# Extremes of attention scores from sums and differences of key pairs, the addition on GpSimd, and TensorE's refill behind its statistics turn

## The chip, the cores and the metric

The kernel runs on one core of one Trainium2 chip. The metric is the device time of one execution in microseconds (us). TensorE does matrix products and transposes, VectorE, ScalarE and GpSimd work elementwise, and SyncE issues transfers. In the profile they are PE (with PEld for its weight loads), DVE, ACT, POOL and SP. PEclk is the granted TensorE clock as a share of full speed: 1.0 is 2.4 GHz, 0.5 is 1.2 GHz.

## The reference

One block of a fused image and text transformer: 8 batches of 164 tokens (36 image patches and 128 text tokens), width 192. Patch embedding, a quantised attention with 12 heads of width 16, then eight routed experts. What matters here is the quantisation of the scores and the row maximum that follows:

```python
def fq_act(x):                      # 8 bits, one scale for the whole tensor
    mn = jnp.minimum(x.min(), 0.0)
    mx = jnp.maximum(x.max(), 0.0)
    scale = jnp.maximum((mx - mn) / 255.0, EPS)
    zp = qmin - jnp.round(mn / scale)
    xq = jnp.clip(jnp.round(x / scale) + zp, qmin, qmax)
    return ((xq - zp) * scale, scale)
...
    attn = jnp.einsum('bhnd,bhmd->bhnm', q, k) * attn_scale
    attn, s_attn = fq_act(attn)
    attn = int_log_softmax(attn, s_attn)     # subtracts the maximum of each row first
    o = jnp.einsum('bhnm,bhmd->bhnd', attn, v)
```

So the largest and the smallest score of the whole tensor must be known before any score can be quantised, and the maximum of every row (12 heads x 1312 tokens) is needed too. q, k and v are integers times one scale by then.

## The kernel before, in words

The 1312 tokens are cut into T = 11 tiles of 128 (the last has 32). Every engine has one program, written out by hand in order; semaphores (`wait_ge`, `then_inc`) join them, and an instruction behind a wait on the same engine waits too. PSUM has eight banks of 512 f32 columns.

The stages around the change, by line:

- **Turning q and k** (PE L484 to L493, DVE L991 to L996, ACT L756 to L765). For each tile PE transposes three blocks of q and three of k (three groups of heads) into PSUM, two buffers each. DVE copies q to `qT` (times a parity mask, so that only the tokens of the right batch meet) and counts `q_ok`; ACT copies k to `kT` in one or two pieces per tile and counts `k_ok`. PE turns tile t only when tile t-2 is copied.
- **First scores** (PE L510 to L521). For a tile of 128 queries the scores of 12 heads lie in four banks, 3 x 164 columns in each; tiles use banks 0 to 3 and 4 to 7 in turn. A tile that crosses a batch border takes 24 products, two that accumulate per head; others take 12. PE writes tile t when DVE has read tile t-2 (`s0_read`).
- **Extremes** (DVE L1002 to L1008). Per tile two reductions read all 1968 columns from PSUM: the row maxima of 12 heads into `rmax`, and one minimum into `ymin`.
- **Refill and statistics turn** (PE L523 to L527). PE computes tile 0's scores anew into banks 0 to 3 (a product with zeros that clears a bank, then `add_scores`), and only then turns DVE's two columns of extremes (`global_stat(2)`, L475 to L480), which DVE awaits.
- **Quantiser and offsets** (DVE L963 to L1052). The scale is made from the turned extremes by a chain of small instructions; then the row offsets `nb`, split into three bf16 parts (`nb_ok`, L1025). PE turns them (L529 to L533), ACT copies them (L769 to L772).
- **Main attention loop**: scores again with the offsets added by a product (`row_maxima`, L499), rounding, exponentials, probabilities, products with v. It reads v from `vmain` and `vrest`, which come over DRAM: ACT casts v (L767, `v_int`), SP stores it and loads it again in 25 transfers (L296 to L307).

ACT's stretch between the last k copy and L770 holds that cast and a table load only; GpSimd's program has nothing between the memsets at the start (L327 to L339) and the additions of a bias at L344.

Of the kernel before, what the change touches and what calls it, by code (L numbers as in the profile page):

```python
# [48 lines left out]
UA = HG  # L49
WARM = (20, 24, 36)  # L50
# [36 lines left out]
def fusion_kernel(nc, x, wlin, blin, txt, wqkv, bqkv, bproj, sww, swb, w1, b1, w2, b2, consts, out):  # L87
    f32, bf16, i16, u16, u32 = (mybir.dt.float32, mybir.dt.bfloat16, mybir.dt.int16, mybir.dt.uint16,
                                mybir.dt.uint32)
# [5 lines left out]
    with ctx:  # L95
# [74 lines left out]
        qT = cut(HG * TOK // 2, bf16).rearrange("p (g n) -> p g n", g=HG)  # L170
        kT = cut(HG * TOK // 2, bf16).rearrange("p (g n) -> p g n", g=HG)
# [25 lines left out]
        qk2 = y.rearrange("p t c -> p (t c)")[:, 0:T * 2 * D].bitcast(bf16).rearrange("p (t k c) -> p t k c", t=T, k=2 * HG)  # L197
        cut(None)
# [38 lines left out]
        def bank(k, n=1):  # L237
            return ps[:, 512 * k:512 * (k + n)]
# [7 lines left out]
        def w2_of(e):  # L246
# [79 lines left out]
        def _(pool):  # L326
# [66 lines left out]
        def scores_view(t, k):  # L393

            if t < T - 1:
                return bank(k, 4).rearrange("p (a c) -> p a c", a=4)[:, :, 0:HG * N]
            return bank(k)[:, 0:HG * N]


        @block.tensor  # L400
        def _(pe):
# [81 lines left out]

            for t in range(T):  # L484
# [42 lines left out]
            global_stat(2)  # L527
# [181 lines left out]
        def _(act):  # L709
# [57 lines left out]
            A(yint.bitcast(bf16)[:, :, 2 * D:], yint[:, :, 2 * D:], ACT.Copy).then_inc(s["v_int"], 1)  # L767
# [117 lines left out]
        def _(dve):  # L885
# [77 lines left out]
            def quantiser(at, mx, mn, kappa=None, kappa255=None):  # L963
# [4 lines left out]
                done(v.tensor_reduce(gcol[:, 1:2], mn, AX.X, ALU.min, negate=True), "g_col")  # L968
# [4 lines left out]
                done(v.tensor_scalar(gred, gred, 0.0, None, ALU.max))  # L973
# [27 lines left out]

            for t in range(T):  # L1002
                dve.wait_ge(s["s0_mm"], t + 1)
                view = scores_view(t, 4 * ((t + 1) % 2))
                full = view.rearrange("p a (g n) -> p a g n", g=HG) if t < T - 1 else view.rearrange("p (g n) -> p g n", g=HG)
                mx = rmax[:, H * t:H * t + units(t)]
# [339 lines left out]
```

## Time and profile before

| | us |
|---|---|
| median of three runs | 399.27 |
| lowest and highest of them | 396.64, 400.45 |
| the profiled execution | 396.4 |
| its span, first to last instruction | 394.6 |

The profile is that of the one profiled execution. A span is divided into busy times of engines; the chain of work that ended last is followed back from the last instruction. Busy time on an engine that is off that chain costs nothing. In a timeline row the first number is the start and the second the length in us, "xN" counts the instructions that are merged into it. In a row of groups the numbers behind the bar are total busy us and mean ns of one.

### The profile page before, as it was taken

What the parts mean: (1) busy time and instruction counts of PE and PEld (TensorE: products, weight loads), DVE (VectorE), ACT (ScalarE), POOL (GpSimd) and SP (SyncE); (2) the same over time, 40 slices, a digit from 0 to 9 for tenths busy, and PEclk for the clock granted to TensorE, in tenths of its full rate; (3) what the DMA queues carried; (4) which work ended last, traced back from release to release, by engine and by line L of the source; (5) the groups of instructions that cost most, each with busy time, mean ns of one, the idle gap of its engine ahead of it and who ended that gap; (6) DMA issues with size and microseconds to landing.
All of it is one profiled execution on the core that took longest, in us unless ns stands there. A gap on an engine that the chain in (4) does not pass through costs nothing.

```text
span 394.6 us, 5014 instructions
## 1 busy us (share of the span) xinstructions
PE 239.8 (61%) x1791; PEld 187.8 (48%) x1791; DVE 272.8 (69%) x740; ACT 165.1 (42%) x261; POOL 42.3 (11%) x54
## 2 busy tenths in 40 slices
PE   7979827433147325665332246476449399999991
PEld 2757515322026225555222244233233389999981
DVE  1779788999955999999999778895983001212211
ACT  1331049000008699999999963034200033222220
POOL 5000000000000000000000003200067001111122
PEclk9989956555555555555555555698558779999996
DMA  8679200310000000000000039940007730000000
GB/s 266 191 215 223 95 0 25 72 6 2 2 0 2 2 0 1 2 0 2 1 0 2 0 72 230 315 183 2 1 20 248 205 98 10 24 10 11 7 13 23
DMA packets 15406, 25.45 MB, mean 64 GB/s; under 512 B 7926, under 2 KB 12681, under 8 KB 14806
## 3 DMA queue, kind: packets, MB, share of 16 engines
q1 hardware_dynamic: 13830, 21.80, 20.1%
q0 software_dynamic: 1440, 2.74, 2.1%
q10 hardware_dynamic: 112, 0.59, 0.5%
q8 instruction: 14, 0.23, 0.3%
q14 instruction: 10, 0.08, 0.1%
HBM read 17.89 MB, written 7.68 MB: 65 GB/s over the span
## 4 chain that ended last, share of the span: by engine, by line
PE 32%; DVE 28%; ACT 22%; issue 8%; DMA 4%; POOL 3%; SPq 0%; DVEq 0%; POOLq 0%; ACTq 0%
PE ps L679 10%; PE ps L691 8%; PE ps L457 6%; DVE ymin L1008 5%; DVE rmax L1007 5%; ACT region L802 5%; ACT region L809 4%; ACT region L792 3%; ACT probsT L825 3%; ACT region L817 3%; POOL slots L350 2%; DMA region<-blin_dram 2%; DVE attn L1247 1%; PE ps L492 1%; PE ps L421 1%
## 5 line engine op out<-in xcount | busy, mean ns | idle before, releaser
L878 ACT ACTIVATE attn<-ps,b_s 128x206 f32<-128x206 f32 x48 | 18.2, 430 | 81.5 <-PE ps L679 81.5
L1092 DVE SCALAR_TENSOR_TENSOR region<-region,sc 128x164 f32<-128x164 f32 x123 | 40.5, 386 | 1.4 <-ACT region L802 1.3
L499 PE MATMUL ps<-sel_b,attn 9*128 9x492 bf16 x41 | 18.9, 586 | 34.9 <-ACT region L792 32.9
L344 POOL TENSOR_TENSOR obuf<-obuf,bproj_b 128x192 f32<-128x192 f32 (+1 forms) x11 | 6.2, 588 | 237.8 <-DVE obuf L1175 237.8
L520 PE MATMUL ps<-attn 32*128 32x164 bf16 (+1 forms) x216 | 13.8, 316 | 25.9 <-DVE ymin L1008 25.6
L1265 DVE COPY attn<-ps 96x412 f32<-96x412 f32 x8 | 4.7, 582 | 34.5 <-PE ps L665 34.5
L679 PE MATMUL ps<-attn,region 96*128 96x206 f32 x144 | 26.1, 337 | 0.0
L409 PE MATMUL ps<-zeros 128*128 128x512 bf16 x80 | 23.9, 471 | 2.5 <-DVE slot L1229 1.3
L1281 DVE TENSOR_TENSOR attn<-ps,region 103x384 f32<-103x384 f32 x8 | 4.5, 558 | 30.1 <-PE ps L691 30.1
L679 PEld LDWEIGHTS ps<-attn,region 96*128 96x128 f32 x144 | 25.2, 189 | 0.0
L506 PE MATMUL ps<-attn 32*128 32x164 bf16 (+1 forms) x216 | 25.1, 338 | 0.0
L457 PE MATMUL ps<-region,xT 96*128 96x288 f32 (+1 forms) x88 | 24.8, 428 | 0.3 <-ACT xT L737 0.3
L691 PE MATMUL ps<-region,attn 128*103 128x192 f32 x144 | 24.4, 326 | 0.7 <-DVE attn L1281 0.7
L520 PEld LDWEIGHTS ps<-attn 32*128 32x128 bf16 (+1 forms) x216 | 10.8, 122 | 28.6 <-issue 28.1
L506 PEld LDWEIGHTS ps<-attn 32*128 32x128 bf16 (+1 forms) x216 | 21.8, 137 | 4.1 <-issue 4.1
L691 PEld LDWEIGHTS ps<-region,attn 128*103 128x103 f32 x144 | 23.1, 169 | 1.0 <-issue 1.0
L1007 DVE TENSOR_REDUCE rmax<-ps 128x12 f32<-128x1968 f32 (+1 forms) x11 | 22.7, 2059 | 0.0
L1008 DVE TENSOR_REDUCE ymin<-ps 128x1 f32<-128x1968 f32 (+1 forms) x11 | 22.6, 2058 | 0.0
L359 POOL DMA_INDIRECT out_dram<-attn,whose x16 | 15.1, 942 | 68.4 <-DVE attn L1284 66.0
L576 PE MATMUL ps<-attn,probsT 108*128 108x96 bf16 (+2 forms) x44 | 7.3, 228 | 24.0 <-DVE obuf L1128 13.8
L802 ACT ACTIVATE region<-region,sc 128x1968 f32<-128x1968 int16 (+1 forms) x11 | 20.1, 1825 | 3.8 <-DVE region L1081 3.8
L770 ACT ACTIVATE attn<-ps 128x128 bf16<-128x128 bf16 x1 | 0.3, 277 | 49.7 <-PE ps L531 49.7
(207 smaller groups left out, 588.9 us busy)
## 6 DMA issues: line engine op xcount, KB each, us to landing
region<-w_dram SPq DMA_DIRECT2D x2, 3456.0 KB, 23.5
slots<-empty SPq DMA_DIRECT2D x1, 2702.0 KB, 15.1
share<-slots SPq DMA_DIRECT2D x8, 337.8 KB, 6.7
w_a<-w_dram SPq DMA_DIRECT2D x2, 1152.0 KB, 18.9
cst<-consts_dram SPq DMA_DIRECT2D x1, 1090.5 KB, 10.4
out_dram<-obuf SPq DMA_DIRECT2D x10, 96.0 KB
share<-x_dram SPq DMA_DIRECT2D x1, 864.0 KB
region<-b_dram SPq DMA_DIRECT2D x1, 768.0 KB, 28.7
```

Source lines behind the costliest of these rows:

```text
L409: mm(bank(5), zeros, zeros.unsqueeze(1).to_broadcast([P, 4, P]), start=True, stop=True)
L457: last = mm(bank(2 + 2 * (t % 3) + a)[0:R, 0:QKV // 2], xT[:, c, P * t:P * t + R], wqkvT[:, c, QKV // 2 * a:QKV // 2 * (a + 1)], start=(c ...
L499: return mm(bank(j)[:, 0:HG * N], nbT[32 * j:32 * j + 3 * HG, P * t:P * (t + 1)], sel_b[32 * j:32 * j + 3 * HG, :], start=start, stop=True ...
L506: last = mm(bank(0 if t == T - 1 else j)[prt, col], qs, k, start=False, stop=True, skip_group_check=True)
L520: last = mm(bank(4 * ((t + 1) % 2) + j)[prt, col], qs, k, start=(k is keys[0]), stop=(k is keys[-1]))
L679: last = mm(bank(2 + 3 * (e % 2) + f // 2)[:, SLOTS * (f % 2):SLOTS * (f % 2 + 1)], w1_of(e)[:, c, P * f:P * (f + 1)], xeT[0:DC, e % 2, c, ...
L691: last = mm(o, hT[:, e % 2, f, HALF * a:HALF * (a + 1)], w2_of(e)[:, f, :], start=(f == 0), stop=(f == FC - 1))
L802: A(bufs["w", t % 2][:, 0:n], bufs["r", t % 2][:, 0:n], ACT.Square, bias=sc[:, 26:27]).then_inc(s["w_ok"], 1)
L878: last = A(hT[:, e % 2, f, :], bank(2 + 3 * (e % 2) + f // 2)[:, SLOTS * (f % 2):SLOTS * (f % 2 + 1)], ACT.Gelu, bias=b1_s[:, e, f:f + 1])
L1007: v.tensor_reduce(mx.rearrange("p (a g) -> p a g", a=4) if t < T - 1 else mx, full, AX.X, ALU.max)
L1008: v.tensor_reduce(ymin[:, t:t + 1], view, AX.XY if t < T - 1 else AX.X, ALU.min).then_inc(s["s0_read"], 1)
L1092: last = v.scalar_tensor_tensor(bufs["e", k][:, ks], bufs["w", k][:, ks], sc[:, 28:29], bufs["pw", k].bitcast(bf16)[:, ks], ALU.add, ALU.mult,
```

## The change

For a key pair a, b (keys n and n + 82 of one batch) DVE makes k_a + k_b and k_a - k_b once, in f16 (`kpair`), in the loop that turns q and k. PE multiplies q with these, so each bank holds 246 sums s = q.a + q.b and 246 differences d = q.a - q.b. Since 2 max(q.a, q.b) = s + |d| and 2 min(q.a, q.b) = s - |d|, ACT writes |d| (`dabs`) and a copy of s (`acopy`) to SBUF; DVE takes the smallest score from s - |d| in one instruction with an accumulator, GpSimd adds s + |d| into `esum`, and DVE takes the row maxima of that. The extremes are twice the scores', so the quantiser halves them. `qT` and `kT` become f16. PE starts the first tile inside the turning loop, at its tile 6 (TQ), and turns the extremes before it refills. ACT's cast of v moves from ahead of the score tiles to behind the second. The diff, cut to its core:

```diff
@@ PE
+            def pair_scores(t):
+                first, R = first_batch(t), rows(t)
+                every = range(first, first + batches(t))
+                pe.wait_ge(s["q_ok"], t + 1 if t == 0 else T)
+                if t == 1:
+                    pe.wait_ge(s["k_ok"], T)
+                pe.wait_ge(s["kpair_ok"], every[-1] // 2 + 1)
+                if t >= 2:
+                    pe.wait_ge(s["s0_low"], t - 1)
+                    pe.wait_ge(s["s0_copy"], t - 1)
+                for g in range(HG):
+                    for j in range(HQ):
...
+                        for c in every:
+                            last = mm(to, qT[rws, g, P * t:P * t + R], kpair[rws, g, c], start=(c == first), stop=(c == every[-1]))
+                last.then_inc(s["s0_mm"], 1)
+
             for t in range(T):
                 R = rows(t)
+                if t == TQ:
+                    pair_scores(0)
                 pe.wait_ge(s["copy_a"], 1 if t < TQ else 2)
...
-            for t in range(T):
...
-                if t >= 2:
-                    pe.wait_ge(s["s0_read"], t - 1)
-                for j, g, prt, col, qs, keys in scores_of(t):
-                    for k in keys:
-                        last = mm(bank(4 * ((t + 1) % 2) + j)[prt, col], qs, k, start=(k is keys[0]), stop=(k is keys[-1]))
-                last.then_inc(s["s0_mm"], 1)
-
-            pe.wait_ge(s["s0_read"], T - 1)
+            for t in range(1, T):
+                pair_scores(t)
+
+            global_stat(2)
+            pe.wait_ge(s["s0_low"], T - 1)
+            pe.wait_ge(s["s0_copy"], T - 1)
             for j in range(HQ):
                 mm(bank(j)[:, 0:HG * N], zeros, sel_b, start=True, stop=True)
                 add_scores(0, j)
-            global_stat(2)
@@ ACT, behind the copies of k
-            A(yint.bitcast(bf16)[:, :, 2 * D:], yint[:, :, 2 * D:], ACT.Copy).then_inc(s["v_int"], 1)
+            for t in range(T):
+                act.wait_ge(s["s0_mm"], t + 1)
+                if t >= 2:
+                    act.wait_ge(s["s0_low"], t - 1)
+                    act.wait_ge(s["s0_sum"], t - 1)
+                A(pairs_in(t, dabs[t % 2]), pairs_view(t, 1), ACT.Abs)
+                A(pairs_in(t, acopy[t % 2]), pairs_view(t, 0), ACT.Copy).then_inc(s["s0_copy"], 1)
+                if t == 1:
+                    A(yint.bitcast(bf16)[:, :, 2 * D:], yint[:, :, 2 * D:], ACT.Copy).then_inc(s["v_int"], 1)
@@ GpSimd, behind its memsets
+            for t in range(T):
+                pool.wait_ge(s["s0_copy"], t + 1)
+                if t >= 2:
+                    pool.wait_ge(s["s0_max"], t - 1)
+                n = units(t) * PAIR
+                pool.tensor_tensor(esum[t % 2][:, 0:n], dabs[t % 2][:, 0:n], acopy[t % 2][:, 0:n], ALU.add).then_inc(s["s0_sum"], 1)
@@ DVE, in the loop that copies q
+                for c in [c for c in range(0, B, 2) if (N * (c + 2) - 1) // P == t]:
+                    dve.wait_ge(s["k_ok"], t + 1)
+                    halves = kT[:, :, N * c:N * (c + 2)].rearrange("p g (b d n) -> p g b d n", b=2, d=2)
+                    v.tensor_tensor(kpair[:, :, c:c + 2, 0, :], halves[:, :, :, 0, :], halves[:, :, :, 1, :], ALU.add)
+                    v.tensor_tensor(kpair[:, :, c:c + 2, 1, :], halves[:, :, :, 0, :], halves[:, :, :, 1, :],
+                                    ALU.subtract).then_inc(s["kpair_ok"], 1)
@@ DVE, the extremes
-            for t in range(T):
-                dve.wait_ge(s["s0_mm"], t + 1)
...
-                v.tensor_reduce(mx.rearrange("p (a g) -> p a g", a=4) if t < T - 1 else mx, full, AX.X, ALU.max)
-                v.tensor_reduce(ymin[:, t:t + 1], view, AX.XY if t < T - 1 else AX.X, ALU.min).then_inc(s["s0_read"], 1)
-            dve.wait_ge(s["s0_read"], T)
-            quantiser(4, rmax, ymin, sc[:, 8:9], sc[:, 9:10])
+            def lowest_score(t):
+                dve.wait_ge(s["s0_copy"], t + 1)
+                if t >= 2:
+                    dve.wait_ge(s["s0_low"], t - 1)
+                v.tensor_tensor_reduce(pairs_in(t, junk[t % 2]), pairs_in(t, dabs[t % 2]), pairs_view(t, 0), 1.0, 0.0, ALU.subtract, ALU.max,
+                                       ymin[:, t:t + 1]).then_inc(s["s0_low"], 1)
+
+            def highest_scores(t):
+                u = units(t)
+                dve.wait_ge(s["s0_sum"], t + 1)
+                v.tensor_reduce(rmax[:, H * t:H * t + u], esum[t % 2][:, 0:u * PAIR].rearrange("p (u n) -> p u n", u=u),
+                                AX.X, ALU.max).then_inc(s["s0_max"], 1)
+
+            for t in range(T):
+                lowest_score(t)
+                if t >= 1:
+                    highest_scores(t - 1)
+            highest_scores(T - 1)
...
+            quantiser(4, rmax, ymin, sc[:, 8:9], sc[:, 9:10], doubled=True)
 
             dve.wait_ge(s["v_zero"], 2)
-            done(v.tensor_scalar(nm, rmax, sc[:, 5:6], MAGIC, ALU.mult, ALU.add))
+            done(v.tensor_scalar(sc[:, 11:12], sc[:, 5:6], 0.5, None, ALU.mult))
+            done(v.tensor_scalar(nm, rmax, sc[:, 11:12], MAGIC, ALU.mult, ALU.add))
```

## Rows read from the trace of the kernel before

**Rows 1.** The page: the span, and TensorE's granted clock in 40 equal slices.
```profile
span 394.6 us, 5014 instructions
...
PEclk9989956555555555555555555698558779999996
```

**Rows 2.** Busy time by stretch: PE, PEld, DVE, ACT, POOL, then PEclk, DMA.
```profile
52.40:65.40 13.00, 7.70 (x78) 6.12 (x78) 11.69 (x19) 10.41 (x21) 0.00 (x0) 0.54 0.00 1
65.45:109.04 43.59, 14.50 (x209) 10.96 (x209) 43.54 (x22) 3.01 (x2) 0.00 (x0) 0.53 0.13 24
```

**Rows 3.** Groups by line and shape in the stretch 65.45 to 109.04.
```profile
L1007 DVE TENSOR_REDUCE rmax<-ps 128x12 f32<-128x1968 f32 x10 | 22.0, 2199 | 0.0
L1008 DVE TENSOR_REDUCE ymin<-ps 128x1 f32<-128x1968 f32 x10 | 22.0, 2198 | 0.0
...
L1007 DVE TENSOR_REDUCE rmax<-ps 128x3 f32<-128x492 f32 x1 | 0.7, 660 | 0.0
```

**Rows 4.** Timeline around the refill, the statistics turn and the offsets.
```profile
107.91 0.59 PE L525 MATMUL ps<-sel_b,zeros 128*128 128x492 bf16 x1 [3.52 <-DVE ymin L1008]
...
109.37 0.17 DVE L968 TENSOR_REDUCE gcol<-ymin 128x1 f32<-128x11 f32 x1
...
112.09 0.69 PE L479 MATMUL ps<-cst,gcol 128*128 128x128 f32 x2
112.89 0.42 DVE L971 TENSOR_REDUCE gred<-ps 128x2 f32<-128x256 f32 x1 [3.36 <-PE ps L479]
...
117.48 0.35 DVE L1025 CAST obuf<-obuf 128x132 bf16<-128x132 f32 x1
...
117.89 1.35 PE L531 MATMUL ps<-ident_b,obuf 128*128 128x128 bf16 x11 [5.11 <-DVE obuf L1025]
```

**Rows 5.** Timeline of the loop that turns q and k, and the cast behind it.
```profile
58.77 6.56 ACT L761 ACTIVATE attn<-ps,cst 128x384 bf16<-128x384 bf16 x18
58.82 6.06 PE L492 MATMUL ps<-ident_b,region 128*128 128x128 bf16 x54 [0.54 <-DVE attn L994]
...
60.24 4.69 DVE L994 TENSOR_TENSOR attn<-ps,cst 128x384 bf16<-128x384 bf16 x8 [0.35 <-PE ps L492]
...
65.21 1.96 ACT L767 ACTIVATE region<-region 128x2112 bf16<-128x2112 int16 x1
```

**Rows 6.** Timeline of PE: a score tile of 24 products and one of 12.
```profile
69.94 1.74 PE L520 MATMUL ps<-attn 32*128 32x164 bf16 x24 [3.39 <-DVE ymin L1008]
...
78.39 0.62 PE L520 MATMUL ps<-attn 32*128 32x164 bf16 x12 [2.49 <-DVE ymin L1008]
```

**Rows 7.** Groups by shape: the nearest instructions to the new ones on DVE and ACT.
```profile
L942 DVE CUSTOM_DVE_ANT_0 region<-ps,region 128x576 f32<-128x576 f32 x10 | 7.5, 754 | 3.7 <-PE ps L457 3.6
...
L1081 DVE TENSOR_TENSOR region<-region 128x492 int16<-128x492 int16 x1 | 0.4, 411 | 0.0
...
L870 ACT ACTIVATE share<-ps 128x512 f32<-128x512 f32 x2 | 1.2, 598 | 2.3 <-PE ps L639 2.3
...
L870 ACT ACTIVATE share<-ps 128x288 f32<-128x288 f32 x1 | 0.4, 412 | 0.1
```

**Rows 8.** Timeline of POOL's memsets and additions, and DVE beside the additions.
```profile
1.07 0.20 POOL L329 MEMSET ones<- 1x128 f32 x1
1.22 0.57 POOL L330 MEMSET region<- 128x576 f32 x1
...
243.73 1.14 POOL L344 TENSOR_TENSOR obuf<-obuf,bproj_b 128x192 f32<-128x192 f32 x2
...
244.00 0.54 DVE L1135 TENSOR_REDUCE ymax<-obuf 128x1 f32<-128x384 f32 x1
244.46 0.54 DVE L1136 TENSOR_REDUCE ymin<-obuf 128x1 f32<-128x384 f32 x1
```

**Rows 9.** Timeline: the loads of v, and the first product that reads them.
```profile
70.71 20.67 SPq L272 DMA_DIRECT2D attn<-v_dram  x25
...
153.30 0.22 PE L576 MATMUL ps<-attn,probsT 108*128 108x48 bf16 x1
```

More of the change, by code:

```diff
@@ L49 @@
 UA = HG
+PAIR = N // 2
 WARM = (20, 24, 36)
@@ L87, in fusion_kernel @@
 def fusion_kernel(nc, x, wlin, blin, txt, wqkv, bqkv, bproj, sww, swb, w1, b1, w2, b2, consts, out):
-    f32, bf16, i16, u16, u32 = (mybir.dt.float32, mybir.dt.bfloat16, mybir.dt.int16, mybir.dt.uint16,
-                                mybir.dt.uint32)
+    f32, bf16, f16, i16, u16, u32 = (mybir.dt.float32, mybir.dt.bfloat16, mybir.dt.float16, mybir.dt.int16,
+                                     mybir.dt.uint16, mybir.dt.uint32)
     ALU = mybir.AluOpType
@@ L169, in fusion_kernel @@
         cut = cutter("attn", 3 * HG * TOK // 2 + 2 * B * D // 2 + T * P // 2)
-        qT = cut(HG * TOK // 2, bf16).rearrange("p (g n) -> p g n", g=HG)
-        kT = cut(HG * TOK // 2, bf16).rearrange("p (g n) -> p g n", g=HG)
+        qT = cut(HG * TOK // 2, f16).rearrange("p (g n) -> p g n", g=HG)
+        kT = cut(HG * TOK // 2, f16).rearrange("p (g n) -> p g n", g=HG)
         vmain = cut(B * D // 2, bf16).rearrange("p (b u d) -> p b u d", b=B, u=H)
@@ L197, in fusion_kernel @@
         qk2 = y.rearrange("p t c -> p (t c)")[:, 0:T * 2 * D].bitcast(bf16).rearrange("p (t k c) -> p t k c", t=T, k=2 * HG)
+        cut(None)
+        junk = [cut(UW // 2) for _ in range(2)]
+        cut(T * D - UW + T * 2 * D)
+        kpair = cut(HG * TOK // 2, f16).rearrange("p (g b d n) -> p g b d n", g=HG, b=B, d=2)
+        cut(T * D - HG * TOK // 2 + T * QKV // 2)
+        dabs, acopy, esum = ([cut(UW // 2) for _ in range(2)] for _ in range(3))
         cut(None)
@@ L397, in scores_view, with pairs_view, pairs_in @@
             return bank(k)[:, 0:HG * N]
+        def pairs_view(t, d):
+            k, cols = 4 * ((t + 1) % 2), slice(HG * PAIR * d, HG * PAIR * (d + 1))
+            if t < T - 1:
+                return bank(k, 4).rearrange("p (a c) -> p a c", a=4)[:, :, cols]
+            return bank(k)[:, cols]
+        def pairs_in(t, buf):
+            if t < T - 1:
+                return buf.rearrange("p (a c) -> p a c", a=4)
+            return buf[:, 0:HG * PAIR]
         @block.tensor
@@ L482, in _ @@
             global_stat(1)
+            def pair_scores(t):
[10 more added lines that the diff above has]
+                    for j in range(HQ):
+                        rws = slice(32 * j, 32 * j + 32)
+                        k = 4 * ((t + 1) % 2)
+                        to = bank(k + j) if t < T - 1 else bank(k)[rws]
+                        to = to[:, 0:HG * N].rearrange("p (d g n) -> p d g n", d=2, g=HG)[:, :, g, :]
+                        for c in every:
+                            last = mm(to, qT[rws, g, P * t:P * t + R], kpair[rws, g, c], start=(c == first), stop=(c == every[-1]))
+                last.then_inc(s["s0_mm"], 1)
             for t in range(T):
                 R = rows(t)
+                if t == TQ:
+                    pair_scores(0)
                 pe.wait_ge(s["copy_a"], 1 if t < TQ else 2)
@@ L961, in _, with quantiser @@
             dve.wait_ge(s["dve_order"], made["dve_order"])
-            def quantiser(at, mx, mn, kappa=None, kappa255=None):
+            def quantiser(at, mx, mn, kappa=None, kappa255=None, doubled=False):
                 dve.wait_ge(s["dve_order"], made["dve_order"])
                 done(v.tensor_reduce(gcol[:, 0:1], mx, AX.X, ALU.max))
-                done(v.tensor_reduce(gcol[:, 1:2], mn, AX.X, ALU.min, negate=True), "g_col")
+                done(v.tensor_reduce(gcol[:, 1:2], mn, AX.X, ALU.max if doubled else ALU.min, negate=not doubled), "g_col")
                 made["g_T"] += 1
@@ L972, in quantiser @@
                 scale, ratio, top, inverse = (sc[:, at + k:at + k + 1] for k in range(4))
-                done(v.tensor_scalar(gred, gred, 0.0, None, ALU.max))
+                if doubled:
+                    done(v.tensor_scalar(gred, gred, 0.0, 0.5, ALU.max, ALU.mult))
+                else:
+                    done(v.tensor_scalar(gred, gred, 0.0, None, ALU.max))
                 done(v.tensor_tensor(scale, gred[:, 0:1], gred[:, 1:2], ALU.add))
@@ L1000, in _ @@
             done(v.tensor_scalar(sc[:, 10:11], sy, 1.0 / 255.0, None, ALU.mult))
[L1002 to L1010 removed]
+            def lowest_score(t):
[9 more added lines that the diff above has]
+                                AX.X, ALU.max).then_inc(s["s0_max"], 1)
+            for t in range(T):
+                lowest_score(t)
+                if t >= 1:
+                    highest_scores(t - 1)
+            highest_scores(T - 1)
+            dve.wait_ge(s["s0_low"], T)
+            dve.wait_ge(s["s0_max"], T)
+            quantiser(4, rmax, ymin, sc[:, 8:9], sc[:, 9:10], doubled=True)
             dve.wait_ge(s["v_zero"], 2)
[L1013 removed]
+            done(v.tensor_scalar(sc[:, 11:12], sc[:, 5:6], 0.5, None, ALU.mult))
+            done(v.tensor_scalar(nm, rmax, sc[:, 11:12], MAGIC, ALU.mult, ALU.add))
             done(v.tensor_scalar(nm, nm, MAGIC, sc[:, 6:7], ALU.subtract, ALU.min))
```

8 lines of the change are left out of this document (2 added, 6 removed).

## The prediction

> **What bounds the kernel now.** I read the busy time by stretch first, then the groups by shape in the stretch that the change rebuilds, then the timelines at its two ends. In the stretch from 65.45 to 109.04 us DVE is busy 43.54 of 43.59 us, PE 14.50, ACT 3.01 and GpSimd not at all [rows 2]. Twenty-two reductions fill it: ten tiles with two of 2.2 us each, and a small last tile [rows 3]. So this stage is DVE's alone, and 43.6 us of a span of 394.6 [rows 1] hang on two instructions per tile. At its end stands a second loss. DVE's two columns of extremes are ready at 109.37 + 0.17 = 109.54, but PE has begun the refill at 107.91 and reaches the turn of the columns at 112.09, so that DVE goes on at 112.89 [rows 4]: 3.35 us, of which the turn itself is 0.69. At the stage's front DVE (11.69 of 13.00 us) and ACT (10.41) are both nearly full [rows 2]; in the loop that turns q and k ACT runs 18 copies in 6.56 us without a gap, PE 54 transposes in 6.06, DVE eight copies in 4.69 [rows 5]. That loop has little room for more.
>
> **The price of each new instruction.** A tile now has 984 columns of sums and 984 of differences.
> - DVE, lowest score (one SBUF and one PSUM input, with accumulator): the like of it takes 754 ns for 576 columns [rows 7]. DVE's slope is (2199 - 660) / (1968 - 492) = 1.04 ns a column [rows 3], so 0.754 + 408 x 1.04 ns = 1.18, with its accumulator read 1.2 us.
> - DVE, row maxima over 984 columns: 0.660 + 492 x 1.04 ns = 1.17 us [rows 3]. A tile costs DVE 2.4 us instead of 4.4.
> - ACT: two f32 copies from PSUM, 598 ns for 512 and 412 for 288 [rows 7], slope 0.83 ns, so 0.598 + 472 x 0.83 ns = 0.99 us. For the absolute value no row exists: from 0.99 up to twice the 512-column copy less a little, 1.15; I take the middle, 1.07. About 2.0 us a tile together.
> - GpSimd's addition: the trace has it for 192 columns only, two in 1.14 us, so 0.55 from start to start and 0.59 long [rows 8]. If all of it grew with the columns, 984 would take 2.82 us; if only a memset's slope grew, (0.57 - 0.20) / 448 = 0.83 ns a column [rows 8], it would take 0.55 + 792 x 0.83 ns = 1.2 us. An addition with two inputs is nearer to the first end; taking off the fixed 0.09 us that the memsets show (0.57 - 576 x 0.83 ns), it is (0.59 - 0.09) / 192 = 2.6 ns a column, 2.6 us.
> - PE: as many products of as many columns as before, 1.74 us for a tile of 24 and 0.62 for one of 12 [rows 6] at the clock of this stretch, 0.53 on average [rows 2], so mostly at 1.2 GHz. The new order of loops I cost at nothing.
>
> The Trainium skill, "GPSIMD Engine Reference", § 3.1, gives a two-input f32 addition about 2.6 cycles per element at 1.2 GHz, which by my estimate is 2.1 us for 984 columns; by that the addition alone would no longer set the pace, and the forecast would change little because of the second ring below.
>
> **The pace of the stage.** Two rings decide it. Ring one: GpSimd alone, 2.6 us a tile; ACT may overwrite `dabs` when the addition two tiles back is done, and its 2.0 us fit under the other addition. Ring two: PE may write tile t when the lowest score of t-2 is taken; then 1.74 (PE) + 2.0 (ACT) + 1.2 (DVE) and three handovers of about 0.1 (0.11 from the turn to DVE, 0.06 from L1025 to PE, [rows 4]) are 5.2 us for two tiles, again 2.6. For the four tiles with 12 products it is 2.05, under DVE's own 2.4. So DVE's 2.4 is the floor, and 2.6 us my value.
>
> **The front.** DVE's pair sums are eight instructions of 492 two-byte columns. A row of that very shape takes 411 ns [rows 7], so 0.8 us per pair of batches, at tiles 2, 5, 7 and 10. Each waits for k's copy of the same tile, which lags q's by half of PE's 0.62 per tile plus ACT's 0.6 less DVE's 0.56, some 0.4 us. Behind them on DVE stand the next copies of q, and PE's next turns wait for those. Two buffers take up about 0.6 of the 1.2; the rest, three times 0.55, stretches the loop (the fourth falls under ACT's first tile). The first score tile inside the loop puts 0.62 on PE [rows 6]. Together 2.25; ends: 0.6 if the buffers hide all, 0.62 + 3 x 1.2 = 4.2 if none. ACT is free at 65.21 + 2.25 = 67.5 instead of 65.21 [rows 5]. The first addition starts at 67.5 + 2.0 + 0.05 = 69.55.
>
> **The walk.** ACT's tile 1 ends at 71.4 and the cast of v, 1.96 us [rows 5], now stands behind it on ACT, so tile 2's copies run from 73.3 to 75.25 and its addition starts at 75.3 instead of 69.55 + 5.2 = 74.75: 0.55 once. Eight additions of 2.6 bring tile 9 to 96.1; then tile 9's maxima (1.2) and the small tile's (0.660 - 246 x 1.04 ns = 0.4) end at 97.7. Before, this point was 109.04: 11.3 us won.
>
> The cast's delay also moves SP's store and the 25 loads of v (20.67 us, [rows 9]) from 70.71 to about 77, so they end near 98; the first product that reads v comes at 153.30 [rows 9], some 14 us earlier then, 139. Costed at nothing; the cover is 40 us. ACT's table load moves behind the last tile and has until the offsets come, about 7 us later: nothing.
>
> **The turn ahead of the refill.** From 109.54 to 112.89 becomes 0.69 + 0.15: 2.5 us won. The refill, 112.09 - 107.91 = 4.18 us on PE, now runs under DVE's chain from 112.89 to the end of L1025 at 117.83, 4.94 us, to which the new small instruction adds 0.2 [rows 4]. It ends about 0.85 us ahead of the turns of the offsets, so it costs nothing here; were it longer by more than that, the excess would be on the path. The added small instruction costs 0.2.
>
> **Sum.** 11.3 + 2.5 - 0.2 = 13.6 us. The profiled execution took 396.4, so 382.8; the median of the runs shown is 2.9 higher, by which it would be 385.7. I predict 384, between the two. Nothing after 118 us is touched: what is won there moves the rest forward.
>
> **The rivals.**
> - *Faster, paced by DVE.* The addition is cheap (any price below 2.3), PE's tiles shorter or at the higher clock, and the front hidden: ten tiles at 2.4, and 1.6 less in front: 2 + 1.6 less, about 380. Against it: ring two stands unless PE's clock rises, and it stays at 0.5 through the slices of this stage [rows 1].
> - *The front and the pace at their upper ends.* 2.82 a tile and 4.2 in front: 2.2 + 2 more, 388, and with PE's new order costing up to a fifth of its tile, 390.
> - *GpSimd and VectorE shut each other out (slower).* If an addition can't run while DVE reads SBUF, a tile takes 2.6 + 1.2 + 1.17 = 5.0 us, and the stage ends at 69.55 + 10 x 5.0 + 1.6 = 121: 12 lost, 2.3 won, 406. It decides from a pace of (109.04 + 2.3 - 69.55 - 1.6) / 10 = 4.0 us. For it: these are the first additions in this kernel beside a busy DVE. Against it: two additions from 243.73 take 1.14 us together while DVE's reductions run beside them from 244.00 on, and the two reductions take 0.54 us each for 384 columns, what DVE's slope and fixed part give (0.660 - 108 x 1.04 ns = 0.55) [rows 3, 8]: neither waits. But those are short.
> - *A partial shutting out*, by the instruction with an accumulator alone: 3.3 to 4 a tile, 391 to 399.
>
> The Trainium skill, "Perfetto Trace Analysis", § Optimizing Scalar/DVE Operations, speaks for the third rival: the two share a read port, so moving work between them might not help. Its "SBUF — State Buffer", § Who interferes with whom, exempts a DVE instruction with at most one SBUF input outside the two-port modes, and both new DVE instructions are of that kind; the rows of the additions beside reductions agree with the second page.
>
> **How the numbers follow.** Forecast, a pace of 2.5 to 2.7 and a front of 1 to 3.5 us: 381 to 388, chance 0.62. Faster rival, 378 to 381: 0.14. Upper ends, 388 to 392: 0.10. Partial shutting out: 0.06. Full: 0.08. The range from 379 to 391 holds the forecast, most of the faster rival and most of the upper ends. About 1% is what a measurement here can tell from no change. Faster by over 1% (below 395.3): 0.62 + 0.14 + 0.10 + 0.02 of the partial case = 0.88; within 1%: 0.04; slower: 0.08.
>
> **What would show it.** In the profile after, the groups of the score stage should read about 1.2 us for both DVE instructions, 1.0 to 1.1 for both ACT ones and 2.6 for GpSimd's, with GpSimd busy nearly throughout; DVE's first small reduction should stand near 97.7 with 0.85 us between the end of the second and the next; and the refill should lie under the chain of small instructions. The prediction is wrong if the addition lasts over 3 us, if PE or ACT show long waits in the turning loop, or if the refill ends after the offsets are ready.

## The result, and the profile after

Five executions of the changed kernel have a median of 378.23 us (377.85 to 383.86); five of the kernel before, beside them, 396.64 (395.25 to 400.45). The ratio is 0.955, its 95% interval 0.951 to 0.958: 16.5 to 19.4 us won. Forecast were 384 us and a range of 379 to 391; the time fell 0.8 us below the range.

The profiled execution of the changed kernel, 383.86 us, is the longest of the five (ratios, here and in the table below, leave out executions more than 1.5% above the fastest of their kernel, medians don't); it loses the time outside the changed stage, most of it to a fall of the granted clock far behind it (shown in the last section). So this text measures the *stage*: from the first small reduction of the first turn of statistics (49.87 us in the trace before, 51.66 in the trace after) to the first small reduction of the second turn. Ahead of that point the change touches nothing; the point itself moves between 49.35 and 51.75 us over the profiles of this text. The two starts, before and after:

```profile
49.87 0.17 DVE L967 TENSOR_REDUCE gcol<-ymax 128x1 f32<-128x11 f32 x1
51.66 0.17 DVE L1015 TENSOR_REDUCE gcol<-ymax 128x1 f32<-128x11 f32 x1
```

Before, the stage took 59.17 us (109.04 - 49.87, [rows 2]), after 44.64 (96.30 - 51.66). To the end of the last cast ahead of the offsets it is 67.96 before (117.48 + 0.35 - 49.87, [rows 4]) and 51.09 after: 16.87 us won where the change is.

Busy time of the changed kernel in the front, in the score stage from ACT's first copy on, and from there to the offsets (columns PE, PEld, DVE, ACT, POOL with their counts, then the granted clock and DMA), which answers to [rows 2]:

```profile
54.20:67.20 13.00, 6.89 (x65) 5.29 (x66) 11.07 (x17) 8.89 (x16) 0.00 (x0) 0.50 0.01 1
69.29:96.30 27.01, 8.94 (x204) 5.96 (x204) 24.22 (x39) 22.16 (x25) 23.10 (x11) 0.50 0.19 37
96.30:102.75 6.45, 4.76 (x18) 1.79 (x18) 4.98 (x20) 0.00 (x0) 0.00 (x0) 0.50 0.08 7
```

Where DVE alone was busy for 43.5 us, three engines now share 27 and each is busy over 80% of it. TensorE was granted 0.50, its lower level of 1.2 GHz, in all three stretches. The groups by shape between 64 and 108 us, which answer to [rows 3]:

```profile
L352 POOL TENSOR_TENSOR region<-region 128x984 f32<-128x984 f32 x10 | 22.4, 2267 | 66.0 <-ACT region L813 65.9
L1064 DVE CUSTOM_DVE_ANT_1 region<-region,ps 128x984 f32<-128x984 f32 x10 | 11.8, 1176 | 2.5 <-ACT region L813 2.4
L1071 DVE TENSOR_REDUCE rmax<-region 128x12 f32<-128x984 f32 x10 | 11.7, 1172 | 0.0
L813 ACT ACTIVATE region<-ps 128x984 f32<-128x984 f32 x10 | 10.0, 1000 | 0.0
L812 ACT ACTIVATE region<-ps 128x984 f32<-128x984 f32 x10 | 10.0, 999 | 2.6 <-POOL region L352 1.9 <-PE ps L528 0.7
```

DVE's two instructions came out as forecast (1.18 and 1.17) and so did ACT's plain copy (1.00); the absolute value costs the same 1.00 instead of 1.07, the addition 2.27 instead of 2.6. The timeline shows what that makes of the pace (start, length, engine):

```profile
71.24 4.49 POOL L352 TENSOR_TENSOR region<-region 128x984 f32<-128x984 f32 x2 [65.04 <-ACT region L813]
76.60 18.72 POOL L352 TENSOR_TENSOR region<-region 128x984 f32<-128x984 f32 x9 [0.88 <-ACT region L813]
...
78.75 1.17 DVE L1064 CUSTOM_DVE_ANT_1 region<-region,ps 128x984 f32<-128x984 f32 x1
80.94 1.17 DVE L1064 CUSTOM_DVE_ANT_1 region<-region,ps 128x984 f32<-128x984 f32 x1
81.20 14.12 POOL L352 TENSOR_TENSOR region<-region 128x984 f32<-128x984 f32 x7
...
83.59 0.99 ACT L812 ACTIVATE region<-ps 128x984 f32<-128x984 f32 x1 [0.35 <-POOL region L352]
84.37 1.17 DVE L1071 TENSOR_REDUCE rmax<-region 128x12 f32<-128x984 f32 x1
84.48 0.98 ACT L813 ACTIVATE region<-ps 128x984 f32<-128x984 f32 x1
84.71 1.02 PE L528 MATMUL ps<-region,attn 32*128 32x164 f16 x24 [1.32 <-DVE ymin L1064]
85.49 1.18 DVE L1064 CUSTOM_DVE_ANT_1 region<-region,ps 128x984 f32<-128x984 f32 x1
...
86.60 1.18 DVE L1071 TENSOR_REDUCE rmax<-region 128x12 f32<-128x984 f32 x1
```

DVE goes from maxima to lowest score after 1.12 us and from lowest score to maxima after 1.11: 2.23 a tile, although the lengths add up to 2.35, because the end of one lies under the start of the next (84.37 + 1.17 = 85.54, and the next starts at 85.49). From 81.20 GpSimd runs seven additions (six of full length, the last of 246 columns) without a gap; it starts one every 2.22 to 2.26 us. Of the two, GpSimd leads here: its additions free ACT's buffers (ACT's wait at 83.59), ACT's copy ends at 84.48 + 0.98 = 85.46, and the lowest score starts at 85.49. Where ACT was ahead, DVE needed 2.19 from one lowest score to the next (78.75 to 80.94). PE's tile of 24 products, 1.74 us before [rows 6], takes 1.02. The second turn and the refill, answering to [rows 4]:

```profile
96.62 0.17 DVE L1016 TENSOR_REDUCE gcol<-ymin 128x1 f32<-128x11 f32 x1
96.84 0.69 PE L505 MATMUL ps<-cst,gcol 128*128 128x128 f32 x2 [4.82 <-DVE gcol L1016]
97.32 0.62 PE L566 MATMUL ps<-sel_b,zeros 128*128 128x492 bf16 x1
97.64 0.42 DVE L1019 TENSOR_REDUCE gred<-ps 128x2 f32<-128x256 f32 x1 [0.85 <-PE ps L505]
...
101.01 0.59 PE L555 MATMUL ps<-attn 32*128 32x164 f16 x3
...
102.40 0.35 DVE L1097 CAST obuf<-obuf 128x132 bf16<-128x132 f32 x1
102.81 1.36 PE L571 MATMUL ps<-ident_b,obuf 128*128 128x128 bf16 x11 [1.21 <-DVE obuf L1097]
```

DVE waits 0.85 us for the turn instead of 3.36, and the refill ends at 101.60, 1.21 before PE is asked for the offsets: it is hidden.

### The profile page after: what moved, and what is told of

It is laid out like the page before. It is cut to its first block, busy times and chain, and to the rows that moved or that the text cites. A ratio compares the mean times of both kernels' runs of the same rounds, so it can differ in the third digit from the quotient of the medians.

```text
span 382.1 us, 5104 instructions
## 1 busy us (share of the span) xinstructions
PE 240.5 (63%) x1791; PEld 184.5 (48%) x1791; DVE 254.8 (67%) x760; ACT 184.1 (48%) x283; POOL 65.3 (17%) x65
## 4 chain that ended last, share of the span: by engine, by line
ACT 22%; PE 21%; DVE 15%; issue 8%; DMA 3%; POOL 3%; SPq 1%; DVEq 0%; POOLq 0%; ACTq 0%
PE ps L731 8%; PE ps L719 8%; ACT region L850 5%; ACT region L857 5%; ACT region L840 4%; ACT probsT L873 3%; ACT region L865 3%; DMA share<-slots 2%; POOL slots L363 2%; DVE attn L1319 1%; PE ps L672 1%; ACT probsT L874 1%; DVE region L1164 1%; DVE region L1175 1%; DVE ymax L1207 1%
## 5 line engine op out<-in xcount | busy, mean ns | idle before, releaser
L352 POOL TENSOR_TENSOR region<-region 128x984 f32<-128x984 f32 (+1 forms) x11 | 23.1, 2124 | 66.0 <-ACT region L813 65.9
L483 PE MATMUL ps<-region,xT 96*128 96x288 f32 (+1 forms) x88 | 26.3, 448 | 0.3 <-ACT xT L777 0.3
L555 PE MATMUL ps<-attn 32*128 32x164 f16 (+1 forms) x216 | 25.1, 338 | 0.0
L555 PEld LDWEIGHTS ps<-attn 32*128 32x128 f16 (+1 forms) x216 | 21.8, 137 | 4.3 <-issue 4.3
L363 POOL DMA_INDIRECT slots<-xs,slot x11 | 15.3, 1394 | 44.5 <-DVE slot L1301 41.5
L548 PEld LDWEIGHTS ps<-sel_b,attn 9*128 9x128 bf16 x41 | 3.2, 98 | 37.3 <-ACT region L840 34.6
L483 PEld LDWEIGHTS ps<-region,xT 96*128 96x128 f32 (+1 forms) x88 | 17.1, 205 | 5.8 <-issue 0.9
L857 ACT ACTIVATE region<-region 128x1968 f32<-128x1968 f32 (+1 forms) x11 | 19.0, 1730 | 0.3 <-DVE region L1164 0.3
```

What stands on the lines that cost most here:

```text
L352: pool.tensor_tensor(esum[t % 2][:, 0:n], dabs[t % 2][:, 0:n], acopy[t % 2][:, 0:n], ALU.add).then_inc(s["s0_sum"], 1)
L363: pool.indirect_dma_start(out=slots, out_offset=bass.IndirectOffsetOnAxis(ap=slot[0:rows(t), t:t + 1], axis=0), in_=xs[0:rows(t), t, :], i ...
L483: last = mm(bank(2 + 2 * (t % 3) + a)[0:R, 0:QKV // 2], xT[:, c, P * t:P * t + R], wqkvT[:, c, QKV // 2 * a:QKV // 2 * (a + 1)], start=(c ...
L548: return mm(bank(j)[:, 0:HG * N], nbT[32 * j:32 * j + 3 * HG, P * t:P * (t + 1)], sel_b[32 * j:32 * j + 3 * HG, :], start=start, stop=True ...
L555: last = mm(bank(0 if t == T - 1 else j)[prt, col], qs, k, start=False, stop=True, skip_group_check=True)
L857: A(e, e, ACT.Ln).then_inc(s["act_order"], 1)
```

## The experiments

The first theory was that DVE and GpSimd pace the stage together (2.23), and that PE's shorter tile and the cheaper addition are why the forecast of 2.6 failed. The rivals: one of the two sets it alone; or the ring of PSUM does (PE's products, ACT's two copies and DVE's lowest score, behind which PE may write the same banks again). The later runs take the parts of the change singly. "Pace" is the distance of one tile's lowest score from the next in the middle of the stage. In the table the total is a median, and the ratio is to the kernel before on the same chip.

| kernel | stage, us | pace, us | total, us | ratio (95%) |
|---|---|---|---|---|
| before | 59.17 | 4.4 | 396.6 | |
| after | 44.64 | 2.22 | 378.23 | 0.955 (0.951 to 0.958) |
| after again | 44.65 | 2.22 | 382.49 | 0.958 (0.952 to 0.965) |
| old order of loops | 46.09 | 2.18 and 2.93 by turns | 379.97 | 0.961 (0.955 to 0.967) |
| half the addition | 44.38 | 2.20 | 379.35 | 0.963 (0.955 to 0.970) |
| half the addition and the lowest score | 41.63 | 1.77 and 2.15 by turns | 376.20 | 0.951 (0.946 to 0.956) |
| two SBUF inputs on DVE | 54.25 | 3.16 | 390.56 | 0.981 (0.974 to 0.987) |
| addition on DVE | 62.95 | 4.30 | 397.92 | 1.002 (0.998 to 1.005) |
| addition on DVE, in order | 54.94 | 3.40 | 390.71 | 0.985 (0.979 to 0.990) |
| turn first, nothing else | 59.23 | 4.4 | 394.58 | 0.990 (0.984 to 0.996) |
| cast of v late | 43.98 | 2.2 | 378.42 | 0.954 (0.949 to 0.960) |
| pair sums on GpSimd | 44.29 | 2.22 | 380.14 | 0.960 (0.954 to 0.967) |
| both of the last two | 43.44 | 2.2 | 381.09 | 0.961 (0.956 to 0.966) |

**The changed kernel again.** No edit.

> The changed kernel itself, as the mark for the runs beside it. Theory: score tiles follow each other every 2.23 us, set by VectorE and GpSimd together (both back to back). Its time should lie 17 to 19 us under the kernel before, and the profile should show the same 2.23, a PE tile of 24 products of 1.02 us, and 0.85 us from the end of the second small reduction to the next.

The stage came out 0.01 us from the first time while the total scattered by 6.6 us (377.77 to 384.39). A difference of stages of some tenths can be read, as long as the granted clock is the same; one of totals under 1% can't.

**The old order of loops.** The products are the same, with the row group of 32 (`j`, which is also the bank) outermost again:

```diff
-                for g in range(HG):
-                    for j in range(HQ):
+                for j in range(HQ):
+                    for g in range(HG):
```

> The changed kernel with the old nesting of the score products (row group j outermost, then g, then the batches). Theory A: the nesting is what made PE's tile of 24 products 1.02 us instead of 1.74; then the tile is 1.74 again, the ring PE, ACT, lowest score is 1.74 + 1.88 + 1.19 + 0.3 = 5.1 us for two tiles, 2.56 a tile for the six tiles that cross a border behind the first two, and the kernel is 1.5 to 2.5 us slower than the changed one. Theory B: f16 operands or the 246-column halves made the tile short; then it stays at 1.02 and nothing changes.

PE and DVE of this kernel:

```profile
78.65 1.74 PE L528 MATMUL ps<-region,attn 32*128 32x164 f16 x24 [1.56 <-DVE ymin L1064]
80.84 1.74 PE L528 MATMUL ps<-region,attn 32*128 32x164 f16 x24 [0.45 <-DVE ymin L1064]
...
79.40 1.17 DVE L1064 CUSTOM_DVE_ANT_1 region<-region,ps 128x984 f32<-128x984 f32 x1
...
82.33 1.18 DVE L1064 CUSTOM_DVE_ANT_1 region<-region,ps 128x984 f32<-128x984 f32 x1 [0.66 <-ACT region L813]
```

Two such tiles by stretch (columns as in the first rows above):

```profile
78.60:82.60 4.00, 3.48 (x48) 2.88 (x48) 3.34 (x5) 2.60 (x3) 3.56 (x3) 0.50 0.47 103
```

The tile of 24 is back at 1.74, with operands of the new 16-bit type and at the same granted clock of 0.50: the order of issue alone is worth 0.72 us a tile. DVE now waits for ACT at every second tile (0.66), and two tiles take 2.18 + 2.93 = 5.11 us. The prediction's second ring, 5.2 for two, was right for this order; with 0.72 less in PE's tile the same ring takes 4.4 in the new one. The old order costs 1.45 us of stage: two steps of 2.93 where 2.23 stood. Tiles with 12 products take 0.6 in either order and leave the ring slack.

**Half the addition, then half the lowest score as well.** From tile 2 on:

```diff
-                n = units(t) * PAIR
+                n = units(t) * PAIR // (2 if 2 <= t < T - 1 else 1)
```

> The changed kernel, with GpSimd adding only half of the columns from tile 2 to tile 9 (the other half of the row maxima is taken from older sums, so the maxima are left out there). GpSimd's addition falls to about 1.15 us. If VectorE's two instructions are a floor of their own, the tiles stay 2.23 us apart and the time is the changed kernel's within 0.5 us. If GpSimd alone sets the pace, they fall to about 1.9 (ACT's two copies, or PE's ring at 1.02 + 1.88 + 1.19 + 0.3 = 4.4 for two tiles, 2.2) and 0.3 to 2.5 us are won.

The second kernel has that edit, and its lowest score reads half the columns. So the first leaves out half of the sums from tile 2 to tile 9, the second half of the candidates for the smallest score as well.

> As the run with half of the addition, and VectorE's lowest score also takes half of the columns only (half of the candidates for the smallest score are left out). VectorE falls to about 0.6 + 1.12 = 1.7 us a tile, GpSimd to 1.15. If VectorE and GpSimd were level at 2.23, the pace falls to the next limit, ACT's 1.88 or the ring at (1.02 + 1.88 + 0.65 + 0.3) / 2 = 1.93, and 2 to 3 us are won. If the ring paced already, the pace falls only by the 0.55 us of lowest score over two tiles, to 1.95 too; the two differ in the run with half of the addition alone and in VectorE's idle time between its instructions.

Groups of the first between 75 and 93 us, then one of the second between the same:

```profile
L1071 DVE TENSOR_REDUCE rmax<-region 128x12 f32<-128x984 f32 x9 | 10.5, 1172 | 0.0
L352 POOL TENSOR_TENSOR region<-region 128x492 f32<-128x492 f32 x8 | 9.8, 1224 | 7.9 <-DVE rmax L1071 7.0 <-ACT region L813 0.9
```

```profile
L1065 DVE CUSTOM_DVE_ANT_1 region<-region,ps 128x492 f32<-128x492 f32 x8 | 5.4, 670 | 2.7 <-ACT region L813 2.6
```

With an addition of 1.22 us GpSimd waits for DVE, and the pace stays at 2.20 (2.19 and 2.23 by turns): GpSimd is not what holds it back by more than 0.03 a tile. With DVE lightened as well two tiles take 1.77 + 2.15 = 3.92, and now DVE waits for ACT. That is the ring of PSUM, of which the lowest score is a part: with its full length (1.18 instead of 0.67) the ring takes 4.43 for two tiles, 2.2 each. So DVE (2.19), the ring (2.2) and GpSimd (2.22 to 2.26) lie side by side, and none of them alone holds the pace back by more than some hundredths. Cheapening the addition alone wins almost nothing, and both together 0.27 a tile. A cheaper lowest score alone wasn't run; GpSimd's rows without a gap say that it would win as little.

**Two SBUF inputs on DVE.** The lowest score reads ACT's copy instead of PSUM:

```diff
-                v.tensor_tensor_reduce(pairs_in(t, junk[t % 2]), pairs_in(t, dabs[t % 2]), pairs_view(t, 0), 1.0, 0.0, ALU.subtract, ALU.max,
+                v.tensor_tensor_reduce(pairs_in(t, junk[t % 2]), pairs_in(t, dabs[t % 2]), pairs_in(t, acopy[t % 2]), 1.0, 0.0, ALU.subtract, ALU.max,
...
```

> The changed kernel, with VectorE's lowest score reading its sums from the copy in SBUF instead of PSUM, so that it has two SBUF inputs. Theory: VectorE and GpSimd share a way into SBUF that an instruction with two SBUF inputs needs; then one waits for the other while both read, the 1.18 us lowest score or the 2.27 us addition gets longer, and the tiles stand 3.3 to 3.5 us apart (2.22 + 1.11), 9 to 12 us slower than the changed kernel. Rival: the two never disturb each other; then all rows keep their lengths and the tiles stay 2.2 us apart.

The maxima as a group between 70 and 105 us, then lowest scores and an addition in the middle of the stage:

```profile
L1071 DVE TENSOR_REDUCE rmax<-region 128x12 f32<-128x984 f32 x10 | 11.7, 1167 | 0.0
...
86.94 2.14 DVE L1064 CUSTOM_DVE_ANT_0 region<-region 128x984 f32<-128x984 f32 x1
88.00 3.20 POOL L352 TENSOR_TENSOR region<-region 128x984 f32<-128x984 f32 x1
90.10 2.14 DVE L1064 CUSTOM_DVE_ANT_0 region<-region 128x984 f32<-128x984 f32 x1
```

Beside each other, the lowest score goes from 1.18 to 2.14 us and the addition from 2.27 to 3.20; the maxima, with one input, stay at 1.17. The stage is 9.6 us longer. The ends show that the two take turns: the first lowest score ends at 89.08, the addition 2.12 later (91.20), the next lowest score 1.04 behind that (92.24). That is 984 columns at the addition's (2267 - 1224) / 492 = 2.12 ns, 2.09 us, and at DVE's slope of 1.04 ns [rows 3], 1.02 us. So the rows fit that neither works while the other does; 3.16 is less than 2.27 + 1.18 because the fixed parts are hidden. It is the prediction's partial shutting out, by the instruction with the accumulator alone, and not the full one of 5.0 a tile, which would have taken in the maxima. The changed kernel avoids it by taking one operand from PSUM. The Trainium skill, "SBUF — State Buffer", § Who interferes with whom, says that a DVE instruction with two SBUF inputs contends with a GpSimd instruction that reads SBUF, and one with at most one SBUF input, outside the two-port modes, doesn't. The trace agrees in both halves (2.14 against 1.18).

**The addition on DVE.** GpSimd's loop is taken out and DVE adds ahead of the maxima, first in the changed kernel's order (lowest score of the next tile, then addition and maxima of this one), then tile by tile. Of the edit, the addition and, in the second kernel alone, the loop:

```diff
-                pool.tensor_tensor(esum[t % 2][:, 0:n], dabs[t % 2][:, 0:n], acopy[t % 2][:, 0:n], ALU.add).then_inc(s["s0_sum"], 1)
...
+                v.tensor_tensor(esum[t % 2][:, 0:n], dabs[t % 2][:, 0:n], acopy[t % 2][:, 0:n], ALU.add).then_inc(s["s0_sum"], 1)
...
             for t in range(T):
                 lowest_score(t)
-                if t >= 1:
-                    highest_scores(t - 1)
-            highest_scores(T - 1)
+                highest_scores(t)
```

> The changed kernel with the addition on VectorE instead of GpSimd. VectorE then has about 1.11 + 1.1 + 1.12 us and two waits on itself a tile, 3.35 to 3.5 us, which is its pace; 10 tiles more by 1.15 to 1.3 us are 10 to 13 us slower than the changed kernel, 388 to 391. It is what GpSimd's part of the change is worth. If the stage were paced by anything else it would be less.

> The changed kernel with the addition on VectorE, and VectorE's order mended: lowest score, addition and maxima of one tile behind each other, so that ScalarE gets its buffers back while the maxima run. In the run before this one the tiles stood 4.3 us apart because ScalarE's two copies lay between the addition of one tile and the lowest score two tiles on. Theory: now VectorE's three instructions alone pace it, 1.11 + 1.1 + 1.12 and two waits on itself, 3.4 us a tile; 10 to 12 us slower than the changed kernel and 5 to 8 faster than before. Rival: GpSimd's part is worth nothing beyond the order, then it comes near the changed kernel.

The first of them, ACT and DVE:

```profile
82.28 0.99 ACT L806 ACTIVATE region<-ps 128x984 f32<-128x984 f32 x1 [2.43 <-DVE region L1067]
...
84.18 1.18 DVE L1058 CUSTOM_DVE_ANT_1 region<-region,ps 128x984 f32<-128x984 f32 x1 [0.81 <-ACT region L807]
```

The second, DVE:

```profile
79.19 1.18 DVE L1067 TENSOR_TENSOR region<-region 128x984 f32<-128x984 f32 x1
80.41 1.18 DVE L1069 TENSOR_REDUCE rmax<-region 128x12 f32<-128x984 f32 x1
81.50 1.17 DVE L1058 CUSTOM_DVE_ANT_1 region<-region,ps 128x984 f32<-128x984 f32 x1
82.60 1.18 DVE L1067 TENSOR_TENSOR region<-region 128x984 f32<-128x984 f32 x1
```

In the changed kernel's order ACT waits 2.43 us for DVE's addition to free its buffer, and DVE 0.81 for ACT: 4.30 a tile instead of the 3.4 expected, and nothing is left of the change (1.002). In order, DVE runs its three instructions with next to no gap, 3.40 a tile. So the algebra alone, with ACT's help, wins about 4 us of stage on DVE (59.17 to 54.94), and the move to GpSimd another 10.3. With two SBUF inputs on DVE, the run before these, the move would have won 0.7 (54.94 to 54.25). Here the addition with two SBUF inputs takes 1.18 us, with GpSimd idle: the 2.14 above is contention, not the price of a second SBUF input.

**The turn first, nothing else.** In the kernel before, `global_stat(2)` is put ahead of the refill:

```diff
+            global_stat(2)
             pe.wait_ge(s["s0_read"], T - 1)
             for j in range(HQ):
                 mm(bank(j)[:, 0:HG * N], zeros, sel_b, start=True, stop=True)
                 add_scores(0, j)
-            global_stat(2)
```

> The kernel before, with nothing changed but PE's turn of the score extremes ahead of the refill. Theory: 3.35 us between the end of the second small reduction and the next one become 0.85, the refill lies under VectorE's chain, and 2.3 to 2.6 us are won (0.6%). Rival: the refill, now behind the turn, is late for the turns of the offsets; then less than 1 us is won and PE's transposes of the offsets start later than 0.1 us after the fifth small instruction that makes them.

```profile
111.02 0.69 PE L479 MATMUL ps<-cst,gcol 128*128 128x128 f32 x2 [5.20 <-DVE gcol L968]
111.81 0.42 DVE L971 TENSOR_REDUCE gred<-ps 128x2 f32<-128x256 f32 x1 [0.85 <-PE ps L479]
```

From the start of the stage to the last cast it is 65.51 us instead of 67.96: 2.45 won (2.5 forecast), and the total is 1.0% down, 0.4 to 1.6%. With the 59.17 - 44.64 = 14.53 of the stage and 0.2 lost to the new small instruction, the parts add up to 16.8 of the 16.87 measured.

**The gap behind tile 1.** In the changed kernel the third lowest score comes 3.61 us behind the second, not 2.2; ACT casts v in between, and GpSimd has begun its first addition late. One kernel moves the cast (`if t == T - 1:` in place of `if t == 1:`), one makes the pair sums on GpSimd ahead of its additions (the core of that edit is below), one does both:

```diff
+            for c in range(0, B, 2):
+                pool.wait_ge(s["k_ok"], (N * (c + 2) - 1) // P + 1)
...
+                pool.tensor_tensor(kpair[:, :, c:c + 2, 0, :], halves[:, :, :, 0, :], halves[:, :, :, 1, :], ALU.add).then_inc(s["kp_half"], 1)
+                pool.tensor_tensor(kpair[:, :, c:c + 2, 1, :], halves[:, :, :, 0, :], halves[:, :, :, 1, :],
+                                   ALU.subtract).then_inc(s["kpair_ok"], 1)
```

> The changed kernel with ScalarE's cast of v behind the last score tile instead of behind the second. Theory: the cast is what puts 3.61 us between the lowest scores of tiles 1 and 2 instead of 2.2; 1.2 to 1.4 us are won (0.35%), and v's loads end near 125, ahead of their first reader near 138. Rival: that gap is the first addition's (it starts only at ScalarE's first copies), then nothing is won.

> The changed kernel with the sums and differences of keys on GpSimd, idle at that time, instead of VectorE. Theory: VectorE's waits for k's copies (1.8 us in all) and its eight instructions (2.7 us) are what stretched the turning loop by 2.3 us; about 1.5 us of it are won back, less some 0.3 for GpSimd being busy with the last pair when the first addition could start. Rival: PE's first score tile inside the loop stretched it; then nothing is won.

> The changed kernel with both: keys' sums and differences on GpSimd, the cast of v behind the last score tile. If the two ramps are apart, the gains add up to 2.5 to 3 us (0.7%) against the changed kernel, and it is the fastest of all; if one hides the other, it is as fast as the better of the two alone.

GpSimd's first five additions with the late cast; then of the third kernel, PE at the score tile in the turning loop, GpSimd's last pair sum and first additions, ACT, and last the stretch of the turning loop (columns as in the first rows above):

```profile
69.80 11.44 POOL L352 TENSOR_TENSOR region<-region 128x984 f32<-128x984 f32 x5 [63.60 <-ACT region L813]
...
64.70 0.39 PE L535 MATMUL ps<-region,attn 32*128 32x164 f16 x12 [0.98 <-POOL region L351]
69.92 1.02 POOL L351 TENSOR_TENSOR region<-attn 128x492 f16<-128x492 f16 x1
70.90 6.71 POOL L358 TENSOR_TENSOR region<-region 128x984 f32<-128x984 f32 x3
73.28 0.99 ACT L819 ACTIVATE region<-ps 128x984 f32<-128x984 f32 x1 [1.51 <-POOL region L358]
...
63.70:70.50 6.80, 3.35 (x67) 2.31 (x66) 3.37 (x10) 5.66 (x14) 6.36 (x7) 1.00 0.01 2
```

The late cast narrows the gap to 2.78 and the stage by 0.66, half of what was expected: GpSimd's additions now stand end to end from the first one on, so a shorter gap has no more to give. GpSimd needs 1.02 us for a pair sum that DVE does in 0.41, PE now waits 0.98 for one, and the move wins 0.35, where 1.2 was expected. Both together win 1.2 of stage (2.5 to 3 were expected), but this is not the sum of the two edits. TensorE was granted 1.00 in the turning loop of that execution (the last row), and 0.50 in that of the pair sums alone; ACT's first copy came 16.37 us into the stage instead of 17.27. From there to the stage's end the two kernels need the same, 27.07 and 27.02: the late cast wins nothing beside the pair sums on GpSimd, since ACT then waits 1.51 for GpSimd's late first addition. None of this shows in the totals, which scatter by more: none of the three is measurably faster than the changed kernel.

## Why the prediction was wrong, step by step

- *What bounds the stage* was right: 14.5 of the 16.9 us won lie where DVE's 43.6 us stood.
- *The front* was right in sum. The first addition starts 19.58 us into the stage (71.24 - 51.66); forecast were 69.55 - 49.87 = 19.68. ACT's first copy comes 17.63 in, 2.29 later than where ACT was free before; 2.25 was the term. How it splits into pair sums and the early score tile isn't shown: with the pair sums off DVE the copy came only 0.36 earlier, and PE waited for GpSimd's instead (0.98).
- *The pace* is the step that failed: 2.6 us a tile in the prediction, 2.2 measured. Tile 2's addition starts 24.94 into the stage (76.60) and not 25.43; the eight additions to tile 9 then take 2.25 each, 8 x 0.35 = 2.8 less. The two make up the 3.2 us by which the stage was missed (47.83 forecast, 44.64 measured). Three terms of the pace were mis-sized:
  - *Ring two*, "the new order of loops I cost at nothing". It shortens PE's tile from 1.74 to 1.02, and the ring from 5.1 for two tiles (measured with the old order; 5.2 forecast) to 4.4.
  - *Ring one*. The addition was scaled from 192 columns with the fixed part of a memset, 0.09. Two lengths of the addition itself, 2.27 for 984 and 1.22 for 492, give 2.12 ns a column, and then 0.59 - 192 x 2.12 ns = 0.18 of fixed part in [rows 8]. Twice the fixed part takes 0.48 ns off each column. The Trainium skill, "GPSIMD Engine Reference", § 3.1, which the prediction cited beside its sum, has 2.6 cycles per element, by estimate 2.1 us; that is nearer to the measured 2.27 than 2.6 is.
  - *DVE's floor*. 2.4 added the lengths of two instructions; from start to start they are 2.19. The "faster" rival came in part: the addition is under its 2.3 and PE's tile shorter at the same clock, as it asked. But the front wasn't hidden, the floor lies 0.2 under its 2.4, and the ring of PSUM and GpSimd stand level with DVE.
- *The rings hid each other's errors only in part.* With ring two as forecast and the real addition, the stage is 1.45 longer (the old order of loops), not 3.2. The dearer addition with the new order wasn't run.
- *The level.* From the profiled execution's 396.4 the measured 16.9 us give 379.5; 384 was placed 1.2 above the prediction's own 382.8, toward a median of three that the wider samples (396.2 to 397.2 in four sets of runs) don't bear out. So 384 - 378.2 = 5.8 are 3.3 of stage, 1.2 of level and 1.3 that lies in the scatter of the rest of the program.
- *The turn ahead of the refill* was right (0.85 between the reductions, 2.45 won), as was the refill's cover (0.85 to spare forecast, 1.2 measured) and the extra small instruction (0.2). v's loads ended near 99 and their first reader came at 138.2, so the later cast cost nothing there.
- *No shutting out* between GpSimd and DVE: right for the operands as they are; with two SBUF inputs on DVE the partial case came true (3.16 a tile, where 3.3 to 4 was priced).

## What to carry to other kernels

Take the pace of a pipelined engine from start to start of its rows, not from their lengths, and price an instruction from two sizes of its own kind, not from the fixed part of another. Don't cost a new order of accumulating products of few rows at nothing: look at the length of the merged row before and after. An addition moved to GpSimd helped DVE here because DVE's instruction beside it takes one operand from PSUM; that choice was worth 9.6 us, nearly all of what the move won. And where three engines are level, making one of them faster wins next to nothing: here it took two.

## What the runs showed of the hardware

**The order of issue on 32 rows.** Twenty-four products of 164 columns, accumulating in pairs, took 1.74 us with the row group outermost and 1.02 with it inside, at a granted clock of 0.50 in both. Twelve products without pairs took 0.62 or 0.63 with it outermost and 0.59 or 0.60 with it inside. The Trainium skill, "TensorE: Matmul & The Clock Gate", § Part 3: Packing small matmuls — row/col tiling, has products of different row groups run side by side, which speaks for the order that alternates; by it alone the twelve should have gained as well, and they gained 0.03. What the trace adds is that the weight loads of a tile of 24 keep PEld busy for 0.72 us in the new order and 1.44 in the old (2.88 for the two tiles above). Why only the tiles with pairs gain much wasn't tried. The loads in the new order:

```profile
84.68 0.72 PEld L528 LDWEIGHTS ps<-region,attn 32*128 32x128 f16 x24 [1.62 <-issue]
```

**The clock behind the stage.** What the total has on the stage's gain is decided later. The stretch of layer norm and logits, in two windows of 5 us (columns as above, the clock after POOL), first in the profiled execution of the changed kernel, then at the same place in that with half the addition:

```profile
249.30:254.30 5.00, 4.55 (x16) 1.20 (x14) 3.84 (x15) 1.84 (x6) 0.00 (x0) 0.70 0.00 0
254.30:259.30 5.00, 4.43 (x15) 1.74 (x14) 0.00 (x0) 1.53 (x5) 0.00 (x0) 0.50 0.01 3
```

```profile
246.90:251.90 5.00, 4.06 (x22) 1.58 (x21) 3.68 (x15) 2.80 (x9) 0.00 (x0) 1.00 0.00 0
251.90:256.90 5.00, 2.31 (x13) 1.31 (x14) 2.31 (x11) 2.22 (x5) 0.00 (x0) 0.69 0.02 5
```

In the one the grant falls to 0.50 some 5 us earlier, a window ahead of the other; from the last cast ahead of the offsets to the end it needs 279.3 us, the other 276.4 and the kernel before 276.8. The code of that stretch is the same in all three but for the 16-bit type of q and k. What makes it fall earlier in one execution than in another these runs don't settle.
